# Causal triangles of the self-attention: added on GpSimd into one value group instead of a second group on TensorE

## The chip, the cores and the metric

The kernel runs on one core of a Trainium2 chip. The metric is the device time of one execution in microseconds (us). The profile is of one execution; its span goes from the first to the last instruction.

## The reference

One decoder layer for a sequence of 1024 tokens of width 128, in float32: layer norm and self-attention, layer norm and cross-attention over 6404 memory rows under a mask, layer norm and a feed-forward block whose operands are quantized to FP4 blocks. Only the self-attention matters here:

```python
qh = q.reshape(b, s, H, HD).transpose(0, 2, 1, 3)            # 16 heads of 8
scores = jnp.einsum('bhqd,bhkd->bhqk', qh, k_rec) / math.sqrt(d)
t = jnp.arange(s, dtype=jnp.float32)
decay = jnp.exp(-LAMBDA_DECAY * jnp.abs(t[:, None] - t[None, :]))
scores = scores * decay[None, None, :, :]
attn = jax.nn.softmax(scores, axis=-1)
out = jnp.einsum('bhqk,bhkd->bhqd', attn, v_rec)
```

The decay factor is exp(-L(i - j)) below the diagonal and exp(-L(j - i)) above it. Both are products of a factor of the query and a factor of the key, so the kernel has two sets of operands, "lower" and "upper". Only a 128x128 block on the diagonal needs both, each for its own triangle.

## The kernel before

The order of the work is written by hand, one instruction stream for each engine, with semaphores between them.

The self-attention goes over 32 **pairs** (`PAIRS`, `n` from 0). A pair is two blocks of four score units, and a ninth unit, `j = 8`, for the diagonal. A unit is a 128x512 bank of transposed scores (keys by queries). In `scores` (L1047) TensorE makes it with one or two bf16 matmuls of 512 columns in all, for `j = 8` with four of 128 columns. Three PSUM banks hold units in turn, so unit u waits for the exponential of unit u - 3 (`s_p`). ScalarE takes the exponential of each unit into `probs` (L672), in the same order. The units j = 0, 2, 4, 6 hold a diagonal block, computed with the lower operands, and `j = 8` holds the same four blocks (one for each of four heads) with the upper operands.

GpSimd then clears with `affine_select` the triangle that is not wanted: in the four lower blocks (128x128, L535) and in the upper unit (128x512, L541). Both go into one semaphore, `s_sel`.

TensorE multiplies the probabilities by the values in `pv` (L1081), the **value group**: four matmuls of 512 columns, each in 32 columns of the array, one group for a block. `pv_diag` (L1094), the **diagonal group**, adds the upper triangles with four such matmuls of 128 columns. Both accumulate into bank 3. ScalarE copies that bank out after every four pairs (`take_oT`, L640, called in the exponentials' order behind the fourth one of pairs 4, 8, ... 28, and at the end).

Between the units stand the **maxima** (`max_turn`, `max_unit`): two bf16 matmuls of 512 columns for the row maxima of a later group of heads, which VectorE reduces (L807). Four a pair; every fourth pair has in one of these places only the small transpose of `max_rows` (L1045), and the pair behind it has two maxima in a row. The maxima are all done with pair 26. Pairs 3 to 23 end on GpSimd with a step of the feed-forward weights' quantization (`quantize_weight`, L488). In pairs 28 to 31 (`EARLY_PAIR`) the first rows of the attention's output go on to the cross-attention between the units (`early`), with mask pieces on GpSimd (`early_mask_piece`).

TensorE's order within a pair (U0 to U8 the units, M a place of `max_turn`, V' the value group of the pair before's second block, D' the diagonal group of the pair before, V the value group of this pair's first block) is

```
before: U0 M U1 V' U2 M U3 D' U4 M U5 U6 V U7 M U8
```

Of the kernel before, what the change touches and what calls it, by code (L numbers as in the profile page):

```python
# [15 lines left out]
P = 128  # L16
# [17 lines left out]
def decoder_layer(nc, x, ctx, mask, w_q, w_k, w_v, w_o, w_down_kv, w_up_k, w_up_v,  # L34
# [44 lines left out]
    with ExitStack() as stack:  # L79
# [3 lines left out]
        def sem(name):  # L83
            return stack.enter_context(nc.semaphore(name))
# [158 lines left out]
        dch = sem("vector_chain")  # L243
        s_mx = sem("max_scores_ready"); s_mxd = sem("max_scores_taken")
        s_mT = sem("maxT_ready"); s_sp = sem("shift_split"); s_sh = [sem("shift_loaded_0"), sem("shift_loaded_1")]
        s_st = sem("scoresT_ready"); s_p = sem("probs_ready"); s_sel = sem("diag_selected")
        s_pv = sem("pv_block_done"); s_pu = sem("pv_diag_done"); s_ot = sem("oT_taken")
        s_o1 = sem("o_rows_ready"); s_o2 = sem("attn_rows_ready"); s_o3 = sem("attnT_psum"); s_o4 = sem("attnT_ready")
        s_o5 = sem("wo_ready"); s_o6 = sem("x2_var_ready"); s_o7 = sem("x2_rstd_ready"); s_o8 = sem("x2n_ready")
        s_o9 = sem("x2nT_psum"); s_o10 = sem("x2nT_ready"); s_qb = sem("qc_biased"); s_q1 = sem("qc_psum"); s_q2 = sem("qc_ready")  # L250
# [22 lines left out]
            return head, (half if on else 1 - half) * TPB + pair, half  # L273

        def max_slot(mu):
            return (mu + max(mu - 1, 0) // UNITS) % 2
# [35 lines left out]
        def _(sp):  # L314
# [109 lines left out]
            sp.wait_ge(s_st, PAIRS * PU)  # L424
            load_mem(0)
            load_early_mask(EM - 1)
            sp.wait_ge(s_pu, PAIRS)
            for i in range(NRING):
                load_mask(i)
                if i < 3:  # L430
# [14 lines left out]
        def _(pool):  # L445
# [83 lines left out]

            for n in range(PAIRS):  # L530
                d0 = 2 * n % NT // 2 * P
                for j in (0, 2, 4, 6):
                    diag = probs[:, j, d0:d0 + P]
                    pool.wait_ge(s_p, n * PU + j + 1)
                    pool.affine_select(out=diag, in_=diag, compare_op=ALU.is_ge, fill=0.0, base=0,  # L535
                                       pattern=[[1, P]], channel_multiplier=-1).then_inc(s_sel, 1)
                    if early_mask(n, j) is not None:
                        early_mask_piece(early_mask(n, j))
                pool.wait_ge(s_p, (n + 1) * PU)
                upper = probs[:, 2 * HG + n % 2, :].rearrange("p (h q) -> p h q", h=HG)  # L540
                pool.affine_select(out=upper, in_=upper, compare_op=ALU.is_ge, fill=0.0, base=-1,  # L541
                                   pattern=[[0, HG], [-1, P]], channel_multiplier=1).then_inc(s_sel, 1)
                if 0 <= n - QUANT_PAIR < 21:
                    quantize_weight((n - QUANT_PAIR) // 7, (n - QUANT_PAIR) % 7)
                if early_mask(n, 2 * HG) is not None:
                    early_mask_piece(early_mask(n, 2 * HG))
                if n == EARLY_PAIR:
                    rstd_of(0, s_o6, s_o7)
                if n == EARLY_PAIR + 1:
                    rstd_of(1, s_o6, s_o7)  # L550
# [19 lines left out]
        def _(act):  # L570
# [67 lines left out]
                    mem_low(step - MEM_LAG)  # L638

            def take_oT(half):  # L640
                act.wait_ge(s_pu, NT // 2 * (half + 1))
                act.activation(oT[:, half, :], PS[:, 3, :], ACT.Copy).then_inc(s_ot, 1)

            def attn_step(t, c):
# [16 lines left out]


            for n in range(PAIRS):
                for j in range(PU):
                    u = n * PU + j
                    act.wait_ge(s_st, u + 1)
                    if j == 2 * HG and n >= 2:
                        act.wait_ge(s_pu, n - 1)
                    if j % HG == 0 and j < 2 * HG and n >= 1:
                        act.wait_ge(s_pv, 2 * n + j // HG - 1)  # L670
                    to = j if j < 2 * HG else 2 * HG + n % 2
                    act.activation(probs[:, to, :], PS[:, u % 3, :], ACT.Exp).then_inc(s_p, 1)  # L672
                    if j == 3 and n > 0 and n % (NT // 2) == 0:
                        take_oT(n // (NT // 2) - 1)
                    if early_step(early_slot(n, j)):
                        attn_step(*early_step(early_slot(n, j)))
            take_oT(NG * NH - 1)

            def exp_piece(t, e):
# [66 lines left out]
        def _(dve):  # L746
# [121 lines left out]
            def masked(n):  # L868
                t, c = n // NC, n % NC
                k0, kw = chunk(c)  # L870
                m = mask_piece_of(n)
                dve.wait_ge(s_ma, n + 1 if n < EM else EM + m + 1)
                dve.wait_ge(s_lg, n + 1)
                if t >= 2:
                    dve.wait_ge(s_pt, n - 2 * NC + 1)
                elif n == 0:
                    dve.wait_ge(s_st, (NG - 1) * PU * BLKS // 2)
                elif n == NC:
                    dve.wait_ge(s_o1, NT)
                    dve.wait_ge(s_pu, PAIRS)  # L880
# [97 lines left out]
        def _(pe):  # L978
# [68 lines left out]
            def scores(n, j):  # L1047
                u = n * PU + j
                gb = 2 * n + j // HG % 2
                g, b = gb // BLKS, gb % BLKS  # L1050
                if j == 0 and gb % NT == 0:
# [28 lines left out]

            def pv(gb):  # L1081
                g, b = gb // BLKS, gb % BLKS
                pe.wait_ge(s_p, gb // 2 * PU + gb % 2 * HG + HG)
                pe.wait_ge(s_sel, gb // 2 * 5 + gb % 2 * 2 + 2)
                if b % NT == 0 and gb > 0:
                    pe.wait_ge(s_ot, gb // NT)
                for i in range(HG):
                    h, kt, _ = unit(b, i)
                    last = pe.matmul(PS[h * VW:(h + 1) * VW, 3, :], v_ext[:, kt, g * HG + h, :],  # L1089
                                     probs[:, (gb % 2) * HG + i, :], start=(b % NT == 0), stop=(b % NT == NT - 1),  # L1090
                                     skip_group_check=True)
                last.then_inc(s_pv, 1)

            def pv_diag(n):  # L1094
                g, b = 2 * n // BLKS, 2 * n % BLKS
                kt = b // NT * TPB + b % NT // 2
                d0 = kt % TPB * P
                pe.wait_ge(s_sel, (n + 1) * 5)
                for h in range(HG):
                    last = pe.matmul(PS[h * VW:(h + 1) * VW, 3, d0:d0 + P], v_ext[:, kt, g * HG + h, :],  # L1100
                                     probs[:, 2 * HG + n % 2, h * P:(h + 1) * P], start=False, stop=True, skip_group_check=True)
                last.then_inc(s_pu, 1)

            def mem_tiles(c):
                if c == 0:
# [100 lines left out]
            for n in range(PAIRS):  # L1206
                mu = UNITS + MAX_LEAD + 4 * n
                scores(n, 0)
                early(n, 0)
                max_turn(mu)  # L1210
                scores(n, 1)
                early(n, 1)
                if n > 0:
                    pv(2 * n - 1)
                scores(n, 2)
                early(n, 2)
                max_turn(mu + 1)
                scores(n, 3)
                early(n, 3)
                if n > 0:  # L1220
                    pv_diag(n - 1)
                scores(n, 4)
                early(n, 4)
                max_turn(mu + 2)
                scores(n, 5)
                early(n, 5)
                scores(n, 6)
                early(n, 6)
                pv(2 * n)
                scores(n, 7)  # L1230
                early(n, 7)
                max_turn(mu + 3)
                scores(n, 8)
                early(n, 8)
            pv(NG * BLKS - 1)
            pv_diag(PAIRS - 1)

            def probs_T(t, c):
                n = t * NC + c
# [118 lines left out]
```

## Time and profile before

| what | us |
|---|---|
| median of 3 runs | 523.34 (522.53, 523.34, 523.40) |
| profiled execution, span from first to last instruction | 520.5 |
| what the median has beyond that span | 2.84 |
| TensorE busy in the span | 488.2 (94%) |
| ScalarE busy | 336.2 (65%) |
| VectorE busy | 357.3 (69%) |
| GpSimd busy | 170.7 (33%) |
| pairs 0 to 31 of the self-attention, about | 62 to 276 of the span |

The only time of the profiled execution that is shown is its span; the 2.84 us are the median less that span. Busy time overlaps between engines, so it does not add up to the span.

### The profile page before, as it was taken

How to read it: one execution, taken by the hardware profiler on the slowest of the kernel's cores; microseconds unless marked ns; L12 is line 12 of the kernel's file. 1: busy time of each engine (PE TensorE's matmuls, PEld its weight loads, DVE VectorE, ACT ScalarE, POOL GpSimd, SP SyncE). 2: the span in 40 equal slices, each digit the busy share in tenths (PEclk: the TensorE clock that was granted, in tenths of full speed). 3: DMA queues.
4: the chain of work that ended last, by engine and by line, in shares of the span. 5: the costliest groups of instructions: out<-in, count | busy, mean ns of one | idle time of the engine just before them, and what ended most of it. 6: DMA issues, size and time to landing. Idle time of an engine off the chain costs nothing.

```text
span 520.5 us, 9777 instructions
## 1 busy us (share of the span) xinstructions
PE 488.2 (94%) x3480; PEld 317.7 (61%) x3480; DVE 357.3 (69%) x858; ACT 336.2 (65%) x659; POOL 170.7 (33%) x292
## 2 busy tenths in 40 slices
PE   7349899999999999998997999999999999999997
PEld 6205332333333333332454999998999999899995
DVE  6899989887878787870445446666666776665354
ACT  5635787877777878787666484746647473738521
POOL 6830023544454444323554322141232322210000
PEclk9858999999999999999999999999999999999999
DMA  8986300025002500003069843435253533310000
GB/s 241 297 277 145 80 14 3 3 61 125 3 1 58 126 4 1 3 1 124 25 169 305 236 149 91 123 98 162 65 157 93 144 110 94 117 55 1 6 6 6
DMA packets 27956, 49.22 MB, mean 95 GB/s; under 512 B 4140, under 2 KB 15860, under 8 KB 27332
## 3 DMA queue, kind: packets, MB, share of 16 engines
q1 hardware_dynamic: 27156, 47.87, 32.7%
q0 software_dynamic: 224, 0.54, 0.4%
q8 instruction: 28, 0.46, 0.4%
q10 hardware_dynamic: 528, 0.18, 0.1%
q14 instruction: 20, 0.16, 0.1%
HBM read 43.67 MB, written 4.72 MB: 93 GB/s over the span
## 4 chain that ended last, share of the span: by engine, by line
PE 78%; DVE 13%; ACT 3%; issue 2%; DMA 2%; POOL 1%; SPq 0%; DVEq 0%; POOLq 0%; ACTq 0%
PE banks L980 54%; PE banks L1089 12%; PE banks L1245 8%; DVE banks L807 6%; PE banks L1100 2%; DMA operands<-query_parts 1%; ACT logits L683 1%; DVE logits L883 1%; ACT probs L672 1%; PE banks L1152 1%; DMA query_parts<-operand_parts 1%; PE banks L1298 0%; DVE xn L772 0%; ACT pT L693 0%; DVE operands L759 0%
## 5 line engine op out<-in xcount | busy, mean ns | idle before, releaser
L672 ACT ACTIVATE probs<-banks 128x512 f32<-128x512 f32 x288 | 160.4, 600 | 49.0 <-PE banks L980 43.4
L807 DVE CUSTOM_DVE_ANT_0 banks<-banks,decay 128x1024 f32<-128x1024 f32 x128 | 155.0, 1244 | 30.2 <-PE banks L980 29.6
L980 PE MATMUL banks<-operands 112*128 112x512 bf16 (+4 forms) x736 | 147.9, 332 | 20.1 <-DMA operands<-query_parts 13.1
L980 PEld LDWEIGHTS banks<-operands 115*128 115x128 bf16 (+1 forms) x736 | 55.1, 98 | 125.9 <-ACT probs L672 55.1
L980 PEld LDWEIGHTS banks<-mem,pT 128*128 128x128 f32 (+1 forms) x816 | 105.6, 191 | 7.8 <-ACT pT L693 0.2
L980 PE MATMUL banks<-mem,pT 128*128 128x128 f32 (+1 forms) x816 | 109.5, 276 | 0.0
L693 ACT ACTIVATE pT<-banks 128x512 f32<-128x512 f32 (+1 forms) x104 | 60.5, 582 | 54.4 <-PE banks L1245 54.4
L883 DVE CUSTOM_DVE_ANT_0 logits<-banks,mring 128x512 f32<-128x512 f32 (+1 forms) x85 | 56.0, 668 | 39.3 <-PE banks L980 26.3
L535 POOL TENSOR_SCALAR_AFFINE_SELECT probs<-probs 128x128 f32<-128x128 f32 x128 | 37.1, 293 | 107.9 <-ACT probs L672 106.0
L1089 PE MATMUL banks<-probs,v_ext 128*32 128x512 f32 x512 | 68.2, 605 | 0.1
L1245 PE MATMUL banks<-ident,logits 128*128 128x128 f32 (+1 forms) x408 | 61.7, 273 | 0.0
L527 POOL TENSOR_SCALAR mring<-mring 128x1024 f32<-128x1024 int32 (+1 forms) x46 | 43.8, 952 | 46.3 <-DMA mring<-in_mask_BxSxS_ik 44.3
L683 ACT ACTIVATE logits<-logits,neg_max 128x1024 f32<-128x1024 f32 (+1 forms) x56 | 58.8, 1051 | 0.0
L514 POOL TENSOR_TENSOR rstd<-mv,half_neg 128x1 f32<-128x1 f32 x16 | 8.8, 550 | 128.7 <-DVE mv L924 79.8
L980 PE MATMUL banks<-memT_hi,qc_hi 128*128 128x512 f32 (+1 forms) x104 | 49.6, 477 | 1.0 <-DVE cmax L883 0.9
L1245 PEld LDWEIGHTS banks<-ident,logits 128*128 128x128 f32 (+1 forms) x408 | 47.9, 140 | 4.0 <-issue 2.2
L980 PE MATMUL banks<-memT_hi,qc_lo 128*128 128x512 f32 (+1 forms) x104 | 40.2, 386 | 0.0
L980 PE MATMUL banks<-memT_lo,qc_hi 128*128 128x512 f32 (+1 forms) x104 | 39.9, 384 | 0.0
L541 POOL TENSOR_SCALAR_AFFINE_SELECT probs<-probs 128x512 f32<-128x512 f32 x32 | 20.4, 639 | 42.8 <-ACT probs L672 42.8
L1089 PEld LDWEIGHTS banks<-probs,v_ext 128*32 128x32 f32 x512 | 10.1, 108 | 21.0 <-ACT probs L672 13.3
L980 PEld LDWEIGHTS banks<-memT_hi,qc_lo 128*128 128x128 f32 x104 | 19.5, 188 | 4.2
L980 PEld LDWEIGHTS banks<-memT_hi,qc_hi 128*128 128x128 f32 x104 | 19.8, 191 | 2.9 <-DVE cmax L883 2.3
(169 smaller groups left out, 494.9 us busy)
## 6 DMA issues: line engine op xcount, KB each, us to landing
mring<-in_mask_BxSxS_ik SPq DMA_DIRECT2D x39, 512.0 KB, 3.6
operands<-key_parts SPq DMA_DIRECT2D x24, 192.0 KB
operands<-query_parts SPq DMA_DIRECT2D x21, 192.0 KB
key_parts<-operand_parts SPq DMA_DIRECT2D x10, 256.0 KB, 3.3
mem<-in_ctx SPq DMA_DIRECT2D x3, 832.0 KB, 8.8
mask<-in_mask_BxSxS_ik SPq DMA_DIRECT2D x9, 256.0 KB, 3.0
pT<-in_mask_BxSxS_ik SPq DMA_DIRECT2D x9, 256.0 KB, 3.1
query_parts<-operand_parts SPq DMA_DIRECT2D x4, 384.0 KB, 4.8
```

What stands on the lines that cost most here:

```text
L527: pool.tensor_scalar(src.bitcast(F32), src, -1.0, -NEG, ALU.add, ALU.mult).then_inc(s_ma, 1)
L535: pool.affine_select(out=diag, in_=diag, compare_op=ALU.is_ge, fill=0.0, base=0, pattern=[[1, P]], channel_multiplier=-1).then_inc(s_sel, 1)
L541: pool.affine_select(out=upper, in_=upper, compare_op=ALU.is_ge, fill=0.0, base=-1, pattern=[[0, HG], [-1, P]], channel_multiplier=1).then ...
L672: act.activation(probs[:, to, :], PS[:, u % 3, :], ACT.Exp).then_inc(s_p, 1)
L683: act.activation(y, y, ACT.Exp, bias=neg_max[:, t:t + 1], accum_out=esum[:, t, e:e + 1]).then_inc(s_e, 1)
L693: last = act.activation(pT[:, n % 3, 0:o], PS[:, 2 + n % 2, 0:o], ACT.Copy)
L807: dve.tensor_tensor_reduce(out=rows, in0=rows, in1=decay[:, off:off + S], scale=1.0, scalar=-3.0e38, op0=ALU.mult, op1=ALU.max, accum_out= ...
L883: dve.tensor_tensor_reduce(out=logits_sb(t)[:, k0:k0 + kw], in0=PS[:, logits_bank(n), 0:kw], in1=mk, scale=1.0, scalar=-3.0e38, op0=ALU.ad ...
L980: return pe.matmul(o, a, b, start=start, stop=stop, skip_group_check=alone)
L1089: last = pe.matmul(PS[h * VW:(h + 1) * VW, 3, :], v_ext[:, kt, g * HG + h, :], probs[:, (gb % 2) * HG + i, :], start=(b % NT == 0), stop=( ...
L1100: last = pe.matmul(PS[h * VW:(h + 1) * VW, 3, d0:d0 + P], v_ext[:, kt, g * HG + h, :], probs[:, 2 * HG + n % 2, h * P:(h + 1) * P], start= ...
L1245: last = pe.transpose(PS[0:kw, 2 + n % 2, j * P:(j + 1) * P], logits_sb(t)[:, k * P:k * P + kw], ident[:, :])
```

## The change

The upper unit becomes the first of a pair: `unit_at(k)` gives for place k = 0 the unit j = 8, and for k = 1 to 8 the units j = 0 to 7. GpSimd clears the unwanted triangles of the upper unit first. Then, for each of the four heads, it clears the lower block's triangle and adds the upper one into it with a `tensor_tensor` of 128x128 (a new instruction, 128 in all), which waits for the select before it by a semaphore of GpSimd's own (`link`). The add counts `s_mg`; the value groups wait for it in place of `s_sel`. `pv_diag` and its 128 matmuls go. Each value group stands one unit later in TensorE's order:

```
after:  U0 M U1 U2 V' M U3 U4 M U5 U6 U7 V M U8
```

where U0 is now the upper unit, U1, U3, U5, U7 are the lower diagonal units j = 0, 2, 4, 6. V needs the adds of U1 and U3, V' those of U5 and U7 of the pair before.

```diff
+        def unit_at(k):
+            return 2 * HG if k == 0 else k - 1
...
             for n in range(PAIRS):
                 d0 = 2 * n % NT // 2 * P
-                for j in (0, 2, 4, 6):
-                    diag = probs[:, j, d0:d0 + P]
-                    pool.wait_ge(s_p, n * PU + j + 1)
-                    pool.affine_select(out=diag, in_=diag, compare_op=ALU.is_ge, fill=0.0, base=0,
-                                       pattern=[[1, P]], channel_multiplier=-1).then_inc(s_sel, 1)
-                    if early_mask(n, j) is not None:
-                        early_mask_piece(early_mask(n, j))
-                pool.wait_ge(s_p, (n + 1) * PU)
                 upper = probs[:, 2 * HG + n % 2, :].rearrange("p (h q) -> p h q", h=HG)
+                pool.wait_ge(s_p, n * PU + 1)
                 pool.affine_select(out=upper, in_=upper, compare_op=ALU.is_ge, fill=0.0, base=-1,
                                    pattern=[[0, HG], [-1, P]], channel_multiplier=1).then_inc(s_sel, 1)
+                if early_mask(n, 0) is not None:
+                    early_mask_piece(early_mask(n, 0))
+                for h in range(HG):
+                    diag = probs[:, 2 * h, d0:d0 + P]
+                    pool.wait_ge(s_p, n * PU + 2 * h + 2)
+                    link(pool.affine_select(out=diag, in_=diag, compare_op=ALU.is_ge, fill=0.0, base=0,
+                                            pattern=[[1, P]], channel_multiplier=-1))
+                    if h == 0:
+                        pool.wait_ge(s_sel, n + 1)
+                    pool.tensor_tensor(diag, diag, upper[:, h, :], ALU.add).then_inc(s_mg, 1)
+                    if early_mask(n, 2 * h + 2) is not None:
+                        early_mask_piece(early_mask(n, 2 * h + 2))
...
             def take_oT(half):
-                act.wait_ge(s_pu, NT // 2 * (half + 1))
+                act.wait_ge(s_pv, NT * (half + 1))
...
-                    if j == 2 * HG and n >= 2:
-                        act.wait_ge(s_pu, n - 1)
+                    if k == 0 and n >= 2:
+                        act.wait_ge(s_mg, HG * (n - 1))
...
             def pv(gb):
                 g, b = gb // BLKS, gb % BLKS
-                pe.wait_ge(s_p, gb // 2 * PU + gb % 2 * HG + HG)
-                pe.wait_ge(s_sel, gb // 2 * 5 + gb % 2 * 2 + 2)
+                pe.wait_ge(s_p, gb // 2 * PU + gb % 2 * HG + HG + 1)
+                pe.wait_ge(s_mg, 2 * (gb + 1))
...
-            def pv_diag(n):
...
-                    last = pe.matmul(PS[h * VW:(h + 1) * VW, 3, d0:d0 + P], v_ext[:, kt, g * HG + h, :],
-                                     probs[:, 2 * HG + n % 2, h * P:(h + 1) * P], start=False, stop=True, skip_group_check=True)
...
                 scores(n, 1)
                 early(n, 1)
+                scores(n, 2)
+                early(n, 2)
                 if n > 0:
                     pv(2 * n - 1)
-                scores(n, 2)
-                early(n, 2)
                 max_turn(mu + 1)
                 scores(n, 3)
                 early(n, 3)
-                if n > 0:
-                    pv_diag(n - 1)
                 scores(n, 4)
                 early(n, 4)
...
                 scores(n, 6)
                 early(n, 6)
-                pv(2 * n)
                 scores(n, 7)
                 early(n, 7)
+                pv(2 * n)
                 max_turn(mu + 3)
                 scores(n, 8)
                 early(n, 8)
             pv(NG * BLKS - 1)
-            pv_diag(PAIRS - 1)
```

The other waits for `s_pu` (SyncE's mask loads, VectorE's first logits of the second row tile) become waits for the last value group.

TensorE's order in pair 1, from U3 to the value group V, before the change (128x512, 128x384 with 128x128: one unit; two 128x512 the first of which waits max_scores_taken: a maxima unit):

```order
L980 MATMUL banks<-operands 128x512 [waits probs_ready]
L1100 MATMUL banks<-probs,v_ext 32x128 [waits diag_selected]
L1100 MATMUL banks<-probs,v_ext 32x128 x3
L980 MATMUL banks<-operands 128x384 [waits probs_ready]
L980 MATMUL banks<-operands 128x128
L980 MATMUL banks<-operands 128x512 [waits max_scores_taken]
L980 MATMUL banks<-operands 128x512
L980 MATMUL banks<-operands 128x512 [waits probs_ready]
L980 MATMUL banks<-operands 128x384 [waits probs_ready]
L980 MATMUL banks<-operands 128x128
L1089 MATMUL banks<-probs,v_ext 32x512 [waits diag_selected,probs_ready]
```

The units here are U3, U4, U5 and U6. The same stretch now:

```order
L986 MATMUL banks<-operands 128x384 [waits probs_ready]
L986 MATMUL banks<-operands 128x128
L986 MATMUL banks<-operands 128x512 [waits probs_ready]
L986 MATMUL banks<-operands 128x512 [waits max_scores_taken]
L986 MATMUL banks<-operands 128x512
L986 MATMUL banks<-operands 128x384 [waits probs_ready]
L986 MATMUL banks<-operands 128x128
L986 MATMUL banks<-operands 128x512 [waits probs_ready]
L986 MATMUL banks<-operands 128x384 [waits probs_ready]
L986 MATMUL banks<-operands 128x128
L1095 MATMUL banks<-probs,v_ext 32x512 [waits diag_merged,probs_ready]
```

The diagonal group (L1100) has left from between U3 and U4, and a fifth unit, U7, has come in ahead of the value group, so U5, U6 and U7 follow each other without other work.

GpSimd's order at the end of pair 3 and in pair 4, before (L541 the upper unit, L495 and L496 a quantization step, L535 the lower blocks):

```order
L541 AFFINE_SELECT probs<-probs 128x512 [waits probs_ready]
L495 TENSOR_TENSOR wguT<-wg_raw,turnT 128x384 [waits ffn_weight_scales_ready]
L496 TENSOR_TENSOR wdT<-wguT 128x384 [waits pool_chain]
L535 AFFINE_SELECT probs<-probs 128x128 [waits probs_ready,pool_chain]
L535 AFFINE_SELECT probs<-probs 128x128 [waits probs_ready] x3
L541 AFFINE_SELECT probs<-probs 128x512 [waits probs_ready]
```

and now (L537 the upper unit, L544 a lower block, L548 its add):

```order
L544 AFFINE_SELECT probs<-probs 128x128 [waits probs_ready]
L548 TENSOR_TENSOR probs<-probs 128x128 [waits pool_chain]
L498 TENSOR_TENSOR wguT<-wg_raw,turnT 128x384 [waits ffn_weight_scales_ready]
L499 TENSOR_TENSOR wdT<-wguT 128x384 [waits pool_chain]
L537 AFFINE_SELECT probs<-probs 128x512 [waits probs_ready,pool_chain]
L544 AFFINE_SELECT probs<-probs 128x128 [waits probs_ready]
L548 TENSOR_TENSOR probs<-probs 128x128 [waits upper_diag_selected,pool_chain]
L544 AFFINE_SELECT probs<-probs 128x128 [waits probs_ready]
L548 TENSOR_TENSOR probs<-probs 128x128 [waits pool_chain]
```

Each lower block's select is followed by its add, and the quantization step stands behind the last add of a pair and ahead of the next pair's upper unit.

## Rows read from the trace of the kernel before

**Rows 1.** The page's part 1: busy us (share of the span), instructions.

```profile
PE 488.2 (94%) x3480; PEld 317.7 (61%) x3480; DVE 357.3 (69%) x858; ACT 336.2 (65%) x659; POOL 170.7 (33%) x292
```

**Rows 2.** Windows, us 65.5 to 233: busy PE, PEld, DVE, ACT, POOL, clock, DMA, GB/s.

```profile
65.50:233.00 167.50, 164.46 (x1214) 57.38 (x1212) 136.54 (x241) 130.98 (x238) 71.71 (x155) 1.00 0.14 31
```

**Rows 3.** Chain of waits, pieces in time order: start us, us, engine, tile, line.

```profile
75.53 0.11 PE banks L1045
...
77.87 1.23 DVE banks L807
...
82.01 0.36 PE banks L1100 x8
...
87.40 0.97 PE banks L980 x4
88.37 0.35 PE banks L1100 x8
```

**Rows 4.** Timeline around a diagonal group: start us, us, engine, instructions merged.

```profile
81.63 0.38 PE L980 MATMUL banks<-operands 115*128 115x512 bf16 x1
...
81.94 0.42 PE L1100 MATMUL banks<-probs,v_ext 128*32 128x128 f32 x8
...
82.05 2.42 ACT L672 ACTIVATE probs<-banks 128x512 f32<-128x512 f32 x4
...
82.30 1.26 PE L980 MATMUL banks<-operands 115*128 115x128 bf16 x7
...
87.78 0.59 PE L980 MATMUL banks<-operands 112*128 112x512 bf16 x2
```

**Rows 5.** Chain of waits in pair 27: two exponentials, a unit, a value group.

```profile
237.04 0.24 ACT probs L672
...
237.54 0.60 ACT probs L672
238.14 0.05 issue
238.19 0.39 PE banks L980 x2
238.58 1.00 PE banks L1089 x8
```

**Rows 6.** Timeline of ScalarE around a copy of bank 3 (L642).

```profile
88.41 0.60 ACT L672 ACTIVATE probs<-banks 128x512 f32<-128x512 f32 x1
88.91 0.59 ACT L642 ACTIVATE oT<-banks 128x512 f32<-128x512 f32 x1
89.38 1.59 ACT L672 ACTIVATE probs<-banks 128x512 f32<-128x512 f32 x3
```

**Rows 7.** GpSimd's groups by line and shape: busy us, mean ns, idle before.

```profile
L535 POOL TENSOR_SCALAR_AFFINE_SELECT probs<-probs 128x128 f32<-128x128 f32 x128 | 37.1, 293 | 107.9 <-ACT probs L672 106.0
L541 POOL TENSOR_SCALAR_AFFINE_SELECT probs<-probs 128x512 f32<-128x512 f32 x32 | 20.4, 639 | 42.8 <-ACT probs L672 42.8
L514 POOL TENSOR_TENSOR rstd<-mv,half_neg 128x1 f32<-128x1 f32 x16 | 8.8, 550 | 128.7 <-DVE mv L924 79.8 <-DVE mv L847 48.8
L502 POOL TENSOR_TENSOR wdT<-wdT,hT 128x384 f32<-128x384 f32 x2 | 2.0, 1002 | 0.0
L502 POOL TENSOR_TENSOR wdT<-wdT,hT 128x352 f32<-128x352 f32 x1 | 0.9, 932 | 0.0
```

**Rows 8.** Timeline: an exponential and the select behind it; two chained steps on GpSimd.

```profile
82.73 0.60 ACT L672 ACTIVATE probs<-banks 128x512 f32<-128x512 f32 x1
83.39 0.29 POOL L535 TENSOR_SCALAR_AFFINE_SELECT probs<-probs 128x128 f32<-128x128 f32 x1 [1.04 <-ACT probs L672]
...
86.84 0.84 POOL L495 TENSOR_TENSOR wguT<-wg_raw,turnT 128x384 f32<-128x384 f32 x1
87.76 0.83 POOL L496 TENSOR_TENSOR wdT<-wguT 128x384 f32<-128x384 f32 x1
```

**Rows 9.** Chain of waits at the end of pair 31.

```profile
274.43 0.60 ACT probs L672
...
275.85 0.47 PE banks L1100 x8
...
276.34 0.61 ACT oT L642
```

More of the change, by code:

```diff
@@ L245, in decoder_layer @@
         s_mT = sem("maxT_ready"); s_sp = sem("shift_split"); s_sh = [sem("shift_loaded_0"), sem("shift_loaded_1")]
-        s_st = sem("scoresT_ready"); s_p = sem("probs_ready"); s_sel = sem("diag_selected")
-        s_pv = sem("pv_block_done"); s_pu = sem("pv_diag_done"); s_ot = sem("oT_taken")
+        s_st = sem("scoresT_ready"); s_p = sem("probs_ready"); s_sel = sem("upper_diag_selected"); s_mg = sem("diag_merged")
+        s_pv = sem("pv_block_done"); s_ot = sem("oT_taken")
         s_o1 = sem("o_rows_ready"); s_o2 = sem("attn_rows_ready"); s_o3 = sem("attnT_psum"); s_o4 = sem("attnT_ready")
@@ L426, in _ @@
             load_early_mask(EM - 1)
-            sp.wait_ge(s_pu, PAIRS)
+            sp.wait_ge(s_pv, NG * BLKS)
             for i in range(NRING):
@@ L531, in _ @@
                 d0 = 2 * n % NT // 2 * P
-                for j in (0, 2, 4, 6):
-                    diag = probs[:, j, d0:d0 + P]
-                    pool.wait_ge(s_p, n * PU + j + 1)
-                    pool.affine_select(out=diag, in_=diag, compare_op=ALU.is_ge, fill=0.0, base=0,
-                                       pattern=[[1, P]], channel_multiplier=-1).then_inc(s_sel, 1)
-                    if early_mask(n, j) is not None:
-                        early_mask_piece(early_mask(n, j))
-                pool.wait_ge(s_p, (n + 1) * PU)
                 upper = probs[:, 2 * HG + n % 2, :].rearrange("p (h q) -> p h q", h=HG)
+                pool.wait_ge(s_p, n * PU + 1)
                 pool.affine_select(out=upper, in_=upper, compare_op=ALU.is_ge, fill=0.0, base=-1,
                                    pattern=[[0, HG], [-1, P]], channel_multiplier=1).then_inc(s_sel, 1)
+                if early_mask(n, 0) is not None:
[10 more added lines that the diff above has]
+                        early_mask_piece(early_mask(n, 2 * h + 2))
                 if 0 <= n - QUANT_PAIR < 21:
                     quantize_weight((n - QUANT_PAIR) // 7, (n - QUANT_PAIR) % 7)
-                if early_mask(n, 2 * HG) is not None:
-                    early_mask_piece(early_mask(n, 2 * HG))
                 if n == EARLY_PAIR:
@@ L663, in _ @@
             for n in range(PAIRS):
-                for j in range(PU):
-                    u = n * PU + j
+                for k in range(PU):
+                    u, j = n * PU + k, unit_at(k)
                     act.wait_ge(s_st, u + 1)
-                    if j == 2 * HG and n >= 2:
-                        act.wait_ge(s_pu, n - 1)
+                    if k == 0 and n >= 2:
+                        act.wait_ge(s_mg, HG * (n - 1))
                     if j % HG == 0 and j < 2 * HG and n >= 1:
@@ L672, in _ @@
                     act.activation(probs[:, to, :], PS[:, u % 3, :], ACT.Exp).then_inc(s_p, 1)
-                    if j == 3 and n > 0 and n % (NT // 2) == 0:
+                    if k == 3 and n > 0 and n % (NT // 2) == 0:
                         take_oT(n // (NT // 2) - 1)
-                    if early_step(early_slot(n, j)):
-                        attn_step(*early_step(early_slot(n, j)))
+                    if early_step(early_slot(n, k)):
+                        attn_step(*early_step(early_slot(n, k)))
             take_oT(NG * NH - 1)
@@ L879, in masked @@
                     dve.wait_ge(s_o1, NT)
-                    dve.wait_ge(s_pu, PAIRS)
+                    dve.wait_ge(s_pv, NG * BLKS)
                 mk = early_mask_room(n) if n < EM else mring[:, m % NRING, (c % 2) * BANK:(c % 2) * BANK + kw]
@@ L1045, in max_rows, with scores @@
                 pe.transpose(PS[0:UNITS, 4 + 2 * rows_slot(g), 0:P], row_max[:, g * UNITS:(g + 1) * UNITS], ident[:, :]).then_inc(s_mT, 1)
-            def scores(n, j):
-                u = n * PU + j
+            def scores(n, k):
+                u, j = n * PU + k, unit_at(k)
                 gb = 2 * n + j // HG % 2
                 g, b = gb // BLKS, gb % BLKS
-                if j == 0 and gb % NT == 0:
+                if k == 0 and gb % NT == 0:
                     hg = gb // NT
@@ L1092, in pv @@
                 last.then_inc(s_pv, 1)
-            def pv_diag(n):
[L1095 to L1099, printed above, removed]
-                    last = pe.matmul(PS[h * VW:(h + 1) * VW, 3, d0:d0 + P], v_ext[:, kt, g * HG + h, :],
-                                     probs[:, 2 * HG + n % 2, h * P:(h + 1) * P], start=False, stop=True, skip_group_check=True)
-                last.then_inc(s_pu, 1)
             def mem_tiles(c):
```

## The prediction, made before the changed kernel ran

> **What bounds the kernel now.** I read the page first, then the stretch that the change touches, then what TensorE does inside a pair. The page says that TensorE is busy 94% of the span [rows 1]; that is an average, so it must be asked of the self-attention alone. From 65.5 to 233 us, pairs 0 to about 25, TensorE is busy 164.5 of 167.5 us, VectorE 136.5, ScalarE 131.0, GpSimd 71.7 [rows 2]. So TensorE bounds this stage, at a granted clock of 1.00 (2.4 GHz), and GpSimd has room. The chain of waits agrees: TensorE's pieces follow each other without a gap (87.40 + 0.97 is 88.37), a pair lasts 6.36 us (82.01 to 88.37), and once in four pairs one VectorE piece stands between them, the row maximum that the second of two successive maxima waits for [rows 3]. The change does not touch that wait: the units between those maxima stay the same.
>
> The reader should see two more things. The diagonal group is on the path and stands alone in the chain with 0.35 us [rows 3]. And ScalarE, although it has a fifth of its time free, hands every unit on with a delay: a unit that TensorE starts at 81.63 has its exponential started at 82.05, 0.42 us later [rows 4]; a second exponential in a row starts 0.50 behind the first (237.04 to 237.54), takes 0.60, and TensorE's waiting unit starts 0.05 after that [rows 5]. With three banks, such a delay costs nothing as long as other matmuls stand between unit u - 3 and unit u. That is what the change moves.
>
> **What is removed.** The diagonal group costs TensorE more than its piece in the chain. The unit ahead of it starts at 81.63, the next one at 82.30: 0.67 us, where two matmuls of 512 columns that follow each other are 0.22 apart (two of 0.38 us fill 0.59) [rows 4]. So a group costs 0.67 - 0.22 = 0.45 us, of which the chain books 0.10 to the neighbours. The Trainium skill has a rule for this difference (TensorEngine Tiling (Array Packing), Key Properties: changing the tiling mode, not only the tile, empties the array). By the chain's 0.35 alone the sum below would come out some 2 us higher, by the rule's reading (0.45) as it stands; the start times agree with the rule. If nothing took its place, 31 groups would give 14 us.
>
> **What is moved.** In the new order U7 stands directly behind U5 and U6, ahead of the value group V. U7 needs the bank of U4, so it waits for U4's exponential. Count from the start of U3, which follows a maxima unit:
> - TensorE's own work up to V: U3, U4, two maxima matmuls, U5, U6, six matmuls of 0.22, 1.32 us; then U7, and V starts 0.31 after it, as the diagonal group does after its unit (81.63 to 81.94) [rows 4]. 1.63 us.
> - The way through ScalarE: 0.42 to the exponential of U3, 0.50 to that of U4, 0.60, 0.05 to U7. U7 starts at 1.57 instead of 1.32. A unit that had to wait for its bank delays the value group behind it further: 238.19 to 238.58 is 0.39 [rows 5], not 0.31. V starts at 1.96 us.
>
> So TensorE waits 1.96 - 1.63 = 0.33 us in every such pair, where before V stood ahead of U7 and its 1 us covered ScalarE's delay. Net: 0.33 - 0.45 = -0.12 us.
>
> In two kinds of pairs it is worse. Every fourth pair has the small transpose (0.11, [rows 3]) in place of the maxima unit between U4 and U5: 0.33 us less cover, wait 0.66, net +0.21. Every fourth pair from 4 on has the copy of bank 3 between the exponentials of U3 and U4; it moves the next exponential by 0.47 (88.91 to 89.38) [rows 6]. Before, the following value group hid that. Now wait 0.80, net +0.35.
>
> **What is added.** A select and an add for each head on GpSimd. V needs the add of U3. From the same zero: U3's exponential ends at 0.42 + 0.60 = 1.02; the select starts 0.06 later (82.73 + 0.60 to 83.39) [rows 8] and takes 0.29 [rows 7]; a chained step follows after 0.08 (86.84 + 0.84 to 87.76) [rows 8]; then the add, and 0.05 to TensorE. An add of 128x128 is not in the trace. Below it is bounded by a third of the 384-column add, 0.33; above by the 0.55 of the other two-input operation, on one column [rows 7]. I take 0.44, the straight line through the 352- and 384-column adds (0.932 and 1.002, the nearest rows in kind). Then V may start at 1.02 + 0.06 + 0.29 + 0.08 + 0.44 + 0.05 = 1.94, just below the 1.96 that it waits for anyway: the add costs nothing up to 0.46, and all of what it takes beyond.
>
> The Trainium skill speaks against this step (GPSIMD Engine Reference, Performance versus the Vector engine: both inputs of a two-input operation share one read port, and such work belongs on VectorE). An estimate from its 4497 ns for 2048 columns and the 384-column row here gives 0.46 for 128 columns; by that V would start at 1.96, the sum would stay as it is to 0.1 us, and the reserve would be gone, so that the first rival begins there.
>
> GpSimd's own time: four selects and adds and their links 4 x 0.81, the upper unit 0.64 [rows 7], is 3.9 us of a pair of about 6.3. The longest quantization step (0.84 + 0.08 + 0.83, [rows 8]) fits ahead of the next U3's exponential. Costed at nothing; if GpSimd fell behind, V would wait for it.
>
> **The sum.** Pair 0 has no diagonal group before: +0.33. Odd pairs 1 to 25: 13 x -0.12 = -1.56. Pairs 2, 6, ... 22: 6 x 0.21 = +1.26. Pairs 4, 8, ... 24: 6 x 0.35 = +2.10. Pairs 26 and 27 have lost most or all of their maxima, and TensorE waits for exponentials there already [rows 5]; taken as 0, between -0.45 and +0.33 each. Pair 28 is one with the copy: +0.35. In pairs 29 to 31 the early logits stand between the units and cover U7: 3 x -0.45 = -1.35. At the end, the last exponential at 275.03 is followed by the upper unit's select, the diagonal group and the copy at 276.34 [rows 9], 1.31 us; now by 0.05 and a value group of 1.0 that ends about 0.1 later: -0.1. In all 2.13 - 1.10 = **+1.0 us**. The profiled span of 520.5 would become 521.5; with the 2.84 us that the median has beyond the span, 523.34 becomes **524.3 us**. All terms have two digits; 0.02 in the 0.12 that occurs so often is 0.6 in the sum. A measurement of this kernel can tell about 0.2% (1.05 us) from no change, so the forecast stands just at that line: a removed 14 us that come back as waits.
>
> **Rivals.**
> - *The add is long.* If it takes 0.55, V waits 0.09 more in some 22 pairs, those without the copy: +2.0, 526.3 us. It decides from 0.46 on. For it: the 0.55 row, and a fixed part of the adds that I have from two close points only. Against: selects of 128 columns take 0.29. Chance 0.25.
> - *Faster: V follows U7 at once.* If the 0.08 behind a waiting unit does not show and the add is near its lower bound, V starts at 1.88: -0.08 in 30 pairs, -2.4, 521.9 us. For it: all places for the 0.39 are in pairs without maxima. Against: it needs both terms; from an add of 0.38 up it fails. Chance 0.15.
> - *The cut is kept.* If U7 found its bank free, TensorE would keep 0.45 in every pair: about -14, 509.4 us. The exponentials' cadence speaks against it: they would have to reach U4 0.25 earlier. Chance 0.05.
> - *The change doesn't bite:* late GpSimd work elsewhere hides both sides, no change. The program's order shows groups gone and adds there. Chance 0.05.
>
> **Chances.** The forecast has 0.50; its own range is 522.9 to 525.6, from the digits and pairs 26 to 28, and about half of it lies within 0.2%, half above. With the rivals: faster by over 0.2%: 0.20; within 0.2%: 0.31; slower by over 0.2%: 0.49. The range runs from the faster rival to beyond the long add, 521.5 to 527.0 us, and leaves out the kept cut and tails of both sides.
>
> **What would show it.** In the chain of waits after, ScalarE pieces (L678) of about 0.2 to 0.3 us and issue gaps between TensorE's pieces of every pair, ahead of U7, none of GpSimd's (L548) or only hundredths; no L1100. Pairs without the copy at 6.2 to 6.3 us, those with it near 6.7, against 6.36 now. TensorE's busy share of the stage falls though it does less. The add at 0.40 to 0.47 us. Wrong would be: U7 starting 1.3 us behind U3 (the cut is kept), V starting over 0.45 behind U7 (the add decides), or GpSimd still busy with a quantization step when U3's exponential ends.

## The result, and the profile after

The changed kernel takes 525.18 us (median of 22 runs, 524.33 to 526.15), the kernel before 523.37 on the same chips: ratio 1.0028, 95% interval 1.0017 to 1.0039. It is slower by 1.8 us; forecast was +1.0 us, 524.3. The profiled execution took 525.27 us, with a span of 523.4.

The page's part 1, the window of [rows 2], and GpSimd's groups in the self-attention's window (busy us, mean ns, idle before), all of the changed kernel:

```profile
PE 481.5 (92%) x3224; PEld 315.6 (60%) x3224; DVE 355.1 (68%) x858; ACT 326.2 (62%) x659; POOL 228.2 (44%) x420
```

```profile
65.50:233.00 167.50, 156.18 (x990) 53.93 (x982) 132.56 (x238) 119.53 (x233) 115.90 (x254) 1.00 0.14 32
```

```profile
L548 POOL TENSOR_TENSOR probs<-probs 128x128 f32<-128x128 f32 x101 | 46.0, 455 | 8.4
L544 POOL TENSOR_SCALAR_AFFINE_SELECT probs<-probs 128x128 f32<-128x128 f32 x101 | 29.5, 292 | 34.1 <-ACT probs L678 28.2
```

TensorE has 256 matmuls less, and in the stage it is busy 8.3 us less than in [rows 2], at the same clock, while the stage is no shorter: the work that went came back as idle time. The chain of waits shows where. In order of time, a pair with the copy of bank 3 and then an ordinary one (start us, us, what):

```profile
143.74 0.24 ACT probs L678
143.98 0.25 issue
144.23 0.59 ACT oT L648
144.82 0.50 ACT probs L678
145.32 0.05 issue
145.37 0.39 PE banks L986
145.76 0.99 PE banks L1095 x8
...
149.60 0.77 PE banks L986 x4
150.37 0.02 issue
150.39 0.24 ACT probs L678
150.63 0.26 issue
150.89 1.09 ACT probs L678 x2
151.98 0.06 issue
152.03 1.07 PE banks L1095 x8
```

V is the L1095 piece at 145.76 and at 152.03 (the first of these is shown from the end of U7, L986; V itself starts at 145.69, as a timeline shows further down). Before, TensorE's pieces stood end to end here [rows 3]; now ScalarE's pieces stand ahead of V in every pair of this stretch. In the ordinary pair the chain names two exponentials, up to 151.98, as what V waited for. That name is wrong. V needs the exponentials up to U4's, which starts at 150.89 and is over when U7 starts at 151.53; the piece that ends at 151.98 is U5's. The timeline of the same stretch shows what ended last among the things that V does need:

```profile
150.39 2.06 ACT L678 ACTIVATE probs<-banks 128x512 f32<-128x512 f32 x4 [0.78 <-PE banks L986]
151.06 0.29 POOL L544 TENSOR_SCALAR_AFFINE_SELECT probs<-probs 128x128 f32<-128x128 f32 x1 [0.30 <-ACT probs L678]
...
151.44 0.45 POOL L548 TENSOR_TENSOR probs<-probs 128x128 f32<-128x128 f32 x1
151.53 0.11 PEld L986 LDWEIGHTS banks<-operands 115*128 115x128 bf16 x2 [0.39 <-ACT probs L678]
...
152.03 0.64 PE L1095 MATMUL banks<-probs,v_ext 128*32 128x512 f32 x4
```

U7 starts at 151.53, 0.05 behind U4's exponential. U3's add ends at 151.44 + 0.45 = 151.89, and V starts 0.145 us behind it. That 0.145 is the same (0.144 to 0.146) in all 22 of the first 28 pairs that have no copy, whatever form U7 has there. In the six with the copy V starts 0.32 behind U7 and 0.45 behind the add, so there the add does not hold it. The timeline of pair 12, U7 and V:

```profile
145.37 0.39 PE L986 MATMUL banks<-operands 115*128 115x512 bf16 x1 [0.58 <-ACT probs L678]
145.69 1.06 PE L1095 MATMUL banks<-probs,v_ext 128*32 128x512 f32 x8
```

The table has the length of a pair, from its first exponential to the next pair's, as most pairs of a kind show it. The runs of the experiments are in it too; their medians come from several chips, on which the kernel before took 523.05 to 523.37 us.

| kernel | with the copy (n = 4, 8, ...) | n = 1, 5, ... | with the transpose (n = 2, 6, ...) | n = 3, 7, ... | median us |
|---|---|---|---|---|---|
| before | 6.36 | 6.37 | 6.05 | 7.48 | 523.37 |
| changed | 6.65 | 6.35 | 6.35 | 7.47 | 525.18 |
| e1 V back | 6.56 | 6.59 | 6.59 | 7.69 | 537.73 |
| e2 no add | 6.65 | 6.17 | 6.17 | 7.28 | 521.16 |
| e3 copy later | 6.42 | 6.35 | 6.35 | 7.47 | 524.78 |
| e4 maxima later | 6.22 | 5.92 | 5.92 | 6.81 | 513.17 |
| e5 before, no diagonal group | 6.15 | 5.91 | 5.90 | 7.02 | 513.01 |
| e6 = e4, copy later | 6.15 | 5.92 | 5.92 | 6.82 | 513.52 |
| e7 V' and last maxima moved | 5.89 | 5.91 | 5.59 | 7.03 | 513.69 |
| e8 before, maxima later | 6.35 | 6.37 | 6.04 | 7.26 | 521.88 |
| e9 waits swapped | 6.65 | 6.26 | 6.26 | 7.37 | 523.03 |
| e10 = e4, waits swapped | 6.22 | 5.90 | 5.90 | 6.80 | 512.57 |
| e11 before, V moved | 6.65 | 6.36 | 6.36 | 7.48 | 529.70 |

From the first to the last exponential of the self-attention the changed kernel takes 2.19 us more: pair 0 +0.16, the 13 odd pairs -0.2 in all, six with the transpose 6 x 0.30 = +1.8, six with the copy 6 x 0.29 = +1.7, pairs 26 and 27 +0.1, pair 28 +0.77, pairs 29 to 31 -1.10, -0.47 and -0.62. The two profiled spans differ by more, 2.9 us, but 1.26 of that lies ahead of the first of these exponentials (60.72 before, 61.98 now). That start varies from run to run: 60.72 to 62.15 in the kernel before and its variants, 60.77 to 63.62 in the changed kernel and its variants.

### The profile page after: what moved, and what is told of

Its sections match the earlier page's. It is cut to its first block, busy times and chain, and to the rows that moved or that the text cites. A ratio compares the mean times of both kernels' runs of the same rounds, so it can differ in the third digit from the quotient of the medians.

```text
span 523.4 us, 9425 instructions
## 1 busy us (share of the span) xinstructions
PE 481.5 (92%) x3224; PEld 315.6 (60%) x3224; DVE 355.1 (68%) x858; ACT 326.2 (62%) x659; POOL 228.2 (44%) x420
## 4 chain that ended last, share of the span: by engine, by line
PE 71%; DVE 12%; ACT 10%; issue 4%; DMA 3%; POOL 0%; SPq 0%; DVEq 0%; POOLq 0%; ACTq 0%
PE banks L986 48%; PE banks L1095 12%; PE banks L1238 8%; ACT probs L678 7%; DVE banks L813 6%; DMA operands<-query_parts 1%; ACT logits L689 1%; ACT oT L648 1%; DMA x_sb<-in_x 1%; DVE logits L889 1%; PE banks L1148 1%; DMA query_parts<-operand_parts 1%; PE banks L1109 0%; PE banks L1291 0%; DVE xn L778 0%
## 5 line engine op out<-in xcount | busy, mean ns | idle before, releaser
L678 ACT ACTIVATE probs<-banks 128x512 f32<-128x512 f32 x288 | 151.3, 606 | 61.7 <-PE banks L986 61.3
L813 DVE CUSTOM_DVE_ANT_0 banks<-banks,decay 128x1024 f32<-128x1024 f32 x128 | 154.3, 1248 | 36.6 <-PE banks L986 36.6
L986 PE MATMUL banks<-operands 112*128 112x512 bf16 (+4 forms) x736 | 149.2, 332 | 27.0 <-DMA operands<-query_parts 13.3
L986 PEld LDWEIGHTS banks<-operands 115*128 115x128 bf16 (+1 forms) x736 | 56.6, 98 | 144.9 <-DVE row_max L813 54.7
L986 PEld LDWEIGHTS banks<-mem,pT 128*128 128x128 f32 (+1 forms) x816 | 105.6, 191 | 7.8 <-ACT pT L699 0.2
L986 PE MATMUL banks<-mem,pT 128*128 128x128 f32 (+1 forms) x816 | 109.5, 276 | 0.0
L1095 PE MATMUL banks<-probs,v_ext 128*32 128x512 f32 x512 | 68.2, 603 | 2.8 <-ACT probs L678 0.3
L548 POOL TENSOR_TENSOR probs<-probs 128x128 f32<-128x128 f32 x128 | 58.4, 456 | 10.6
L544 POOL TENSOR_SCALAR_AFFINE_SELECT probs<-probs 128x128 f32<-128x128 f32 x128 | 37.4, 292 | 40.2 <-ACT probs L678 33.1
L986 PE MATMUL banks<-memT_hi,qc_hi 128*128 128x512 f32 (+1 forms) x104 | 49.3, 474 | 1.0 <-DVE cmax L889 0.9
L986 PE MATMUL banks<-memT_hi,qc_lo 128*128 128x512 f32 (+1 forms) x104 | 40.2, 386 | 0.0
L986 PE MATMUL banks<-memT_lo,qc_hi 128*128 128x512 f32 (+1 forms) x104 | 39.9, 384 | 0.0
L537 POOL TENSOR_SCALAR_AFFINE_SELECT probs<-probs 128x512 f32<-128x512 f32 x32 | 20.3, 635 | 44.4 <-ACT probs L678 43.3
L1095 PEld LDWEIGHTS banks<-probs,v_ext 128*32 128x32 f32 x512 | 10.7, 107 | 19.1 <-ACT probs L678 9.5
L986 PEld LDWEIGHTS banks<-memT_hi,qc_lo 128*128 128x128 f32 x104 | 19.5, 188 | 4.1
```

What stands on the lines that cost most here:

```text
L544: link(pool.affine_select(out=diag, in_=diag, compare_op=ALU.is_ge, fill=0.0, base=0, pattern=[[1, P]], channel_multiplier=-1))
L548: pool.tensor_tensor(diag, diag, upper[:, h, :], ALU.add).then_inc(s_mg, 1)
L813: dve.tensor_tensor_reduce(out=rows, in0=rows, in1=decay[:, off:off + S], scale=1.0, scalar=-3.0e38, op0=ALU.mult, op1=ALU.max, accum_out= ...
L986: return pe.matmul(o, a, b, start=start, stop=stop, skip_group_check=alone)
```

## The experiments

Two theories stood after the result. **A**: in pairs without the copy, V waits for U3's add. **B**, the prediction's: U7 waits for ScalarE, V follows it, and the add ends in time. Each run is given as a ratio to the kernel before, on the same chip.

**e1: V put back ahead of U7.**

```diff
-                scores(n, 7)
-                early(n, 7)
                 pv(2 * n)
+                scores(n, 7)
+                early(n, 7)
```

> The changed kernel with V alone put back between U6 and U7, so that U7 has V's 1 us of cover again. Theory A (V waits for U3's add): in the profile after, V starts 0.145 us behind the end of U3's add in 22 pairs and 2.06 behind the start of U3; it will start there again, now with U7 (0.22) still to come behind it, so that an ordinary pair grows by about 0.2 us, 6.35 to 6.55 or so; 22 to 28 such pairs, +5 to +6 us: 530 to 531. Theory B (the prediction's: ScalarE's delay at U7 is what holds V): U7 no longer waits, V starts 1.63 behind U3, an ordinary pair falls by 0.43 to about 5.93, 22 pairs, -9 us or more: 514 to 516.

Measured: 537.73 us, ratio 1.0275 (1.0248 to 1.0302). B is out: with U7's cover back the kernel gets slower. V starts 0.145 behind an add here too, and ordinary pairs take 6.59, 0.24 more, as A expects. The other 7 us or so were not expected. In some nine pairs with a long quantization step GpSimd itself is the chain, and they take another 0.2 to 0.5; in pair 29 another 3.0 appear (10.91 in place of 7.88). The chain of waits across two such pairs:

```profile
151.87 1.51 POOL wdT L503
...
153.44 0.64 POOL probs L537
...
155.19 0.47 POOL probs L548
155.66 0.14 issue
155.80 1.06 PE banks L1095 x8
```

**e2: the adds left out**, `tensor_tensor` removed and its count `s_mg` put on the select.

> The changed kernel without the adds (the upper triangles' part of the weighted sum is left out), the selects signal V directly; order of TensorE unchanged. Theory A (U3's add holds V, and V follows a waiting unit at 0.32 as in the pairs with the copy): V starts at 1.57 + 0.32 = 1.89 behind U3 in place of 2.06, -0.17 in 22 pairs, -3.7 us: 521.5. Theory B (V follows a waiting unit at 0.39 at the earliest): 1.96, -0.10 in 22 pairs, -2.2 us: 523.0. If neither holds V (a fixed 0.50 behind a unit that waited): no change, 525.2.

Measured: 521.16 us, ratio 0.9957 (0.9942 to 0.9972); the pairs without the copy fall by 0.18, those with it stay. That is A's -0.17. The chain and the timeline of one pair without adds:

```profile
151.38 0.39 PE banks L983 x2
151.77 0.99 PE banks L1092 x8
```

```profile
151.38 0.11 PEld L983 LDWEIGHTS banks<-operands 115*128 115x128 bf16 x2 [0.39 <-ACT probs L675]
...
151.70 1.06 PE L1092 MATMUL banks<-probs,v_ext 128*32 128x512 f32 x8
```

U7 starts at 151.38 and V at 151.70, 0.32 later. The 0.39 of the chain is U7's own length, up to its end; the next piece is shown from there and not from its start.

**e3: the copy of bank 3 one exponential later** (`k == 3` to `k == 4`).

> The changed kernel with the copy of bank 3 one exponential later (behind U4's, not ahead of it). Theory: in pairs 4, 8, ... 24 U7 no longer waits for a U4 exponential that the copy held up; they fall from 6.65 to the 6.35 of the others, 6 x -0.30 = -1.8 us; pair 28, where the copy stands beside the early logits, may lose or gain some tenths: 523 to 524. If the copy only moves the wait (V now waits for the copy's end, 1.42 + 0.59 + 0.05 behind U3, 2.06): the same 6.35, since the add holds V until there too. If it is not the place of the copy: 525.2.

Measured: 524.78 us, ratio 1.0030 (1.0013 to 1.0046). The pairs with the copy fall to 6.42, not 6.35, and pair 28 loses 0.49 (9.10 in place of 8.61), so that by the pairs 0.9 us is left of the 1.8; the measured ratio cannot be told from the changed kernel's 1.0028, and the forecast of 523 to 524 missed. V now waits for the copy itself:

```profile
144.19 0.50 ACT oT L648
144.69 0.14 issue
144.83 1.07 PE banks L1095 x8
```

There is 0.14 between the copy and V, the same as between an add and V. So that step does not belong to GpSimd.

**e9: the two waits of a value group swapped.**

```diff
-                pe.wait_ge(s_p, gb // 2 * PU + gb % 2 * HG + HG + 1)
                 pe.wait_ge(s_mg, 2 * (gb + 1))
+                pe.wait_ge(s_p, gb // 2 * PU + gb % 2 * HG + HG + 1)
```

> The changed kernel with the two waits at the head of a value group in the other order (first for the adds, then for the exponentials); nothing else. In the profile after, V starts 0.145 us behind the end of U3's add, where a unit starts 0.05 behind the exponential that it waits for; the program carries the second wait as an instruction of its own ahead of the group. Theory: the extra 0.09 is the step from that instruction to the group; with the exponentials' wait (long over) as the separate one, V starts about 0.07 behind the add, -0.07 in 22 pairs, -1.6 us: 523.6, ordinary pairs 6.28. Rival: it is the way from GpSimd to TensorE, or the drained array, and the order of the waits does nothing: 525.2, 6.35.

Measured: 523.03 us, ratio 0.9989 (0.9972 to 1.0005). This is some 2.0 us less than the changed kernel (1.0028, with an interval of 1.0017 to 1.0039). V starts 0.055 behind the add, and the pairs without the copy fall by 0.09, so the rival is out. The timeline:

```profile
149.35 0.46 POOL L548 TENSOR_TENSOR probs<-probs 128x128 f32<-128x128 f32 x1
149.45 0.11 PEld L986 LDWEIGHTS banks<-operands 115*128 115x128 bf16 x2 [0.39 <-ACT probs L678]
149.87 0.16 PEld L1095 LDWEIGHTS banks<-probs,v_ext 128*32 128x32 f32 x8 [0.30 <-POOL probs L548]
```

Of the two waits one rides on the group's first instruction, a weight load, and the other stands ahead of it as an instruction of its own. In both kernels the one that stands alone has the line of the second wait, L1090: the wait written first rides. In the changed kernel that is the exponentials', here it is the adds'. With the add's wait riding there, the profile names GpSimd as what V waited for, which it did not in the changed kernel.

**e4: the first three maxima units one unit later.**

```diff
-                max_turn(mu)
                 scores(n, 1)
                 early(n, 1)
+                max_turn(mu)
...
-                max_turn(mu + 1)
                 scores(n, 3)
                 early(n, 3)
+                max_turn(mu + 1)
...
-                max_turn(mu + 2)
                 scores(n, 5)
                 early(n, 5)
+                max_turn(mu + 2)
```

> The changed kernel with the first three maxima units of a pair each one unit later: U0 U1 M U2 V' U3 M U4 U5 M U6 U7 V M U8. Three in place of one maxima unit (two matmuls of 0.22) hardly changes any wait of VectorE, but two of them now stand between U3 and U7. Theory A: TensorE has 1.76 us of work between U3 and U7 in place of 1.32, U7 starts at 1.76 with its bank free (1.57), V at 2.07 just behind the add (2.05): the idle 0.43 of 22 pairs is gone, and most of it in the 6 pairs with the copy (U7 at 2.04 there): about -0.43 x 22 - 0.35 x 6 = -11.5 us, 513 to 514, ordinary pairs at 5.93. Rival: the maxima then wait for VectorE (1.41 us each, two units apart), and give most of it back: 518 to 525.

Measured: 513.17 us, ratio 0.9805 (0.9785 to 0.9825). Ordinary pairs are at 5.92: with another 0.44 us of TensorE's work between U3 and U7 next to nothing in them waits. V still starts 0.146 behind the add, but that holds it by 0.02 us at most: with the waits swapped as well (e10) these pairs are only 0.01 to 0.02 shorter. The chain of waits is TensorE's alone there:

```profile
106.74 2.06 PE banks L986 x12
108.80 1.01 PE banks L1095 x8
109.81 1.85 PE banks L986 x11
```

**e8: the same order of the maxima in the kernel before**, as a control.

> Control: the kernel before with its first three maxima units one unit later, as in the changed kernel that took 513.17 us. Theory: before the change no unit of an ordinary pair waits (V and the diagonal group cover U7), so there is nothing to gain but some tenth of the once-in-four wait of the maxima: 522 to 523. Rival: the spacing of the maxima is itself worth the 12 us, with or without the change: 511 to 514.

Measured: 521.88 us, ratio 0.9974 (0.9963 to 0.9985). Only the pairs with two successive maxima move much, by 0.22 in six of them. So of the 12 us between the changed kernel and e4 some 1.3 come with the order of the maxima itself; the rest are the changed kernel's own waits, covered.

**e5: the kernel before without its diagonal groups** (`pv_diag` and its calls removed; waits on its count go to the value groups and the selects).

> The kernel before without its diagonal groups (the upper triangles' part of the weighted sum is left out; the upper unit's exponential waits for the select of two pairs earlier in place of the group; the order of everything else is kept). It asks what the removed work alone is worth. By the prediction's 0.45 us each, 31 groups and the last one's 0.4: -14 us, 509. By the chain's 0.35 each: -11, 512. If the groups covered waits that come up without them, still less: above 512, with pairs well over the 5.92 to 5.94 that 6.37 - 0.45 gives.

Measured: 513.01 us, ratio 0.9807 (0.9787 to 0.9826): 10.2 us, not 14. Pairs n = 1, 5, ... fall by 0.46, as the 0.45 says; those with the transpose by 0.15 and those with the copy by 0.21. There the group had covered another wait. Pairs 26 to 28 do not change.

**e11: the move alone**, V' behind U2 and V behind U7 in the kernel before, diagonal groups kept.

> The kernel before with the move alone: V' behind U2 and V behind U7, as in the changed kernel, the diagonal group and its place between U3 and U4 kept, no adds. Theory: the diagonal group is itself part of the cover between U3 and U7, 1.32 + 0.45 = 1.77 us against the 1.57 to 1.74 of ScalarE's way, and there is no add for V to wait for, so ordinary pairs stay at 6.36; only the pairs with the transpose (1.44 of cover) and those with the copy (ScalarE's way 2.2) lose 0.3 to 0.4 each, some 4 to 6 us, and pair 28 some tenths: 527 to 530. Rival: the move by itself costs every pair the 0.25 to 0.33 of U7's wait: 22 pairs more, 533 to 537.

Measured: 529.70 us, ratio 1.0111 (1.0086 to 1.0136). Odd pairs are unchanged. Those with the transpose lose 0.31, with the copy 0.29, pair 28 loses 0.78 and pair 29 2.66 (11.64 in place of 8.98). The diagonal group between U3 and U4 covers U7, as the chain shows: TensorE's pieces stand end to end.

```profile
108.85 0.76 PE banks L980 x3
109.61 0.35 PE banks L1100 x8
109.96 1.41 PE banks L980 x8
111.37 1.00 PE banks L1089 x8
```

**e6, e7, e10: ways to a faster kernel.** e6 is e4 with the copy one exponential later (not in pair 28), e7 has the order U0 M U1 U2 M U3 V' U4 M U5 U6 M U7 V U8, e10 is e4 with the waits of e9.

> The changed kernel with the maxima one unit later, as in the run with 513.17 us, and the copy of bank 3 one exponential later in all pairs with it but pair 28 (where that cost 0.49 us). Theory: the pairs with the copy still stand at 6.22 to 6.31 there, since the copy holds U4's exponential; they fall to about 6.0 to 6.1, 6 x -0.2 = -1.2 us: 512.0. If U7 was not what held those pairs: 513.2.

> The changed kernel in another order: U0 M U1 U2 M U3 V' U4 M U5 U6 M U7 V U8 (V' one unit and two maxima later, the last maxima unit ahead of U7 in place of behind V). Theory: V' stands between U3 and U7 with 1 us, so U7 and the add are covered with room to spare, and the pairs without other waits fall to 5.92; what is left is the once-in-four wait of two maxima on VectorE: 512 to 514, like the order with the maxima one unit later, though the covering work is another. Rival: the last maxima unit, two units behind the one ahead of it, waits for VectorE in every pair (0.2 us or more): 518.

> The order with the maxima one unit later (513.17 us) with the two waits of a value group swapped as well. There V stands at 2.07 us behind U3 by TensorE's own work and could start at 2.05 by the add, so nothing is left to gain in ordinary pairs: 513.2, at most 0.3 less. If ordinary pairs fall below 5.90, V was still waiting there.

Measured: e6 513.52 us, ratio 0.9818 (0.9798 to 0.9837); e7 513.69, 0.9817 (0.9797 to 0.9837); e10 512.57, 0.9784 (0.9760 to 0.9808). e6 missed: the pairs with the copy fall only by 0.07, and pairs 5, 13 and 21 take 0.20 to 0.23 more. In pair 5 GpSimd's select and add are in the chain:

```profile
95.05 0.26 POOL probs L544
...
95.38 0.47 POOL probs L548
95.84 0.14 issue
95.98 1.06 PE banks L1095 x8
```

e7 gets rid of the same waits by V' as cover instead of a maxima unit; its pairs 1, 3 and 5 take 0.7 to 1.0 more than the others of their kind, with VectorE's maxima (L813) in the chain. e10 is the fastest that ran; beside e4 its gain of 0.6 is within the two intervals.

## Why the prediction was right or wrong

- **The direction: right. The size, +1.0 for +1.8, came so close partly by luck.** A removed cost of some 10 us (e5) came back as waits, and the sum landed near no change, on the slow side. But terms that were 2.4 us too low stand against terms that were 1.4 too high. Too low: the odd pairs by 1.35, those with the transpose by 0.56, pair 28 by 0.42, pairs 26 and 27 by 0.11. Too high: those with the copy by 0.36, pair 0 by 0.17, pairs 29 to 31 by 0.84.
- **0.45 us for a diagonal group: right** where nothing else waits (0.46 in e5's odd pairs), against the chain's 0.35. By the Trainium skill (TensorEngine Tiling (Array Packing), Key Properties) the array is emptied at a change of mode. The 0.46 fits that, though no run here shows the emptying by itself. By the chain's 0.35 the sum would have come out 2.9 us higher (29 pairs of 0.10), not 2. **"31 groups would give 14 us": too large.** e5 gives 10.2, because in two kinds of pairs the group itself was cover, and pairs 26 to 28 gain nothing.
- **U7 at 1.57 us behind U3: right.** It is 151.53 - (150.39 - 0.42) = 1.56.
- **The add: 0.44 taken, 0.455 measured.** The estimate from the Trainium skill's 4497 ns for 2048 columns (GPSIMD Engine Reference, Performance versus the Vector engine) and the 384-column row was 0.46; the trace agrees with it.
- **"V starts 0.39 behind a waiting unit": wrong.** It is 0.32 (e2, and the pairs with the copy). The 0.39 of [rows 5] was a piece of the chain, the length of a unit, read as a distance between starts. The timeline of the kernel before has that same value group at 238.51, 0.32 behind the unit's start at 238.19 [rows 5]:

```profile
238.18 0.11 PEld L980 LDWEIGHTS banks<-operands 115*128 115x128 bf16 x2 [0.39 <-ACT probs L672]
...
238.51 1.07 PE L1089 MATMUL banks<-probs,v_ext 128*32 128x512 f32 x8
```

- **"0.05 to TensorE" behind the add: wrong, and this decided.** I took the step of a unit that waits for one exponential. V has two waits, and the one for the adds stood alone ahead of it: 0.145, and 0.055 where it rides (e9). So V could start at 1.02 + 0.07 + 0.29 + 0.08 + 0.455 + 0.145 = 2.06 (2.06 measured), not 1.94, and the add held it, where I had the add done in time. The two errors, 0.07 too late by U7 and 0.12 too early by the add, left V only 0.10 off (1.96 for 2.06). With 0.32 and 0.145 the terms come out as measured: ordinary pairs 2.06 - 1.63 - 0.45 = -0.02 (forecast -0.12, measured -0.01 to -0.02); with the transpose, 0.33 less cover, +0.31 (forecast +0.21, measured +0.30); with the copy 2.04 + 0.32 - 1.63 - 0.45 = +0.28 (forecast +0.35, measured +0.29).
- **The rivals.** The one called "the add is long" named the mechanism, at a wrong price: the add is not long, its hand-over is. Its point of decision, an add of 0.46, lay at 0.455 - (2.06 - 1.89) = 0.28 in truth. "V follows U7 at once" was half right (0.32), but the add kept V from it. "The cut is kept" is what e4 makes of the kernel by another order.
- **Pairs 28 to 31: off in both directions. The end: right.** Pair 28 cost 0.77 in place of 0.35; the move alone costs it 0.78 (e11). Pairs 29 to 31 gave 2.19 in place of 1.35; the groups' removal alone gives 1.39 there (e5), and what gives the other 0.8 stays open. In pair 29 a mask piece (0.62) and a step `rstd` (0.58) on GpSimd stand in the chain before, and nothing of GpSimd's in it now. From the last exponential to the copy's start the kernel before takes 1.91 [rows 9], the changed one 1.79 by the rows below: -0.12 for the -0.1 forecast.

```profile
277.88 0.61 ACT probs L678
...
278.54 1.10 PE banks L1095 x8
...
279.67 0.61 ACT oT L648
```

- **GpSimd's other time "at nothing": right for the changed kernel, with little to spare.** e1 and e6 show GpSimd in the chain in pairs behind a long quantization step.
- **What would show it.** One of the signs misled. "None of GpSimd's in the chain" held to the letter while an add was what V waited for. The other sign, "V starting over 0.45 behind U7", was met with 0.50 and told the truth, as did the pairs without the copy, at 6.35 in place of 6.2 to 6.3.

## What to carry to other kernels

Work that is removed from the bounding engine may be the cover of another engine's delay: ask of each stretch what its consumers wait for once it is shorter, and move other independent work there (here the first three maxima units of a pair, each one unit later: some 10 of the 12 us) before judging the removal. Where an instruction has several waits, put the one that ends last in the place where it rides on the instruction (here, where it is written first). Read distances from the starts in a timeline, and check the releaser that a chain names against what the code needs.

## What was not expected of the hardware

- A wait that stands alone ahead of a group costs 0.09 us more than one that rides on its first instruction: 0.145 against 0.055 behind an add, and 0.14 behind a copy by ScalarE, so it is not a matter of the engine that signals.
- What makes pair 29 lose 2 to 3 us in e1 and e11 stays open. In both, as in the kernel before, its chain goes through the mask piece and `rstd` on GpSimd.
